# Routing a grouped feed-forward inside the loop of the attention ahead of it, with expert slots handed out in pages

**Trace summary.** One profiled execution on the slowest core, in us unless ns is written; L12 is line 12 of the kernel. 1 busy time (PEld: TensorE's weight loads), 2 busy tenths in 40 slices (PEclk: granted clock), 3 DMA queues, 4 the chain that ended last, 5 costly groups with the idle time before them and its releaser, 6 DMA issues. The chain is left out here.

```text
span 2996.9 us, 51610 instructions
## 1 busy us (share of the span) xinstructions
PE 2436.3 (81%) x15726; PEld 2188.4 (73%) x15726; DVE 1812.2 (60%) x4175; ACT 1156.4 (39%) x2459; POOL 1433.2 (48%) x1351
## 2 busy tenths in 40 slices
PE   4799999999999999609600699999967888849999
PEld 4699999999998989508500588888866766628887
DVE  3677777777777776586830355555546666555555
ACT  2344444444444444203100466666642222223332
POOL 0323322332232222107877788888867777513333
PEclk8899999999999999859855799999988778769999
DMA  2211111112111120103225799999974444320001
GB/s 78 81 62 58 58 58 61 58 61 75 62 58 59 63 75 26 54 1 130 97 100 164 230 301 297 298 299 299 296 223 128 126 127 131 98 67 17 11 10 50
DMA packets 263759, 340.53 MB, mean 114 GB/s; under 512 B 41740, under 2 KB 214632, under 8 KB 263688
## 3 DMA queue, kind: packets, MB, share of 16 engines
q1 hardware_dynamic: 230850, 272.81, 29.2%
q0 software_dynamic: 23040, 58.75, 6.4%
q10 hardware_dynamic: 9798, 8.08, 0.9%
HBM read 199.22 MB, written 136.55 MB: 112 GB/s over the span
## 5 line engine op out<-in xcount | busy, mean ns | idle before, releaser
L1759 POOL TENSOR_TENSOR r_w_lo<-r_w_raw,r_w_hi 128x768 fp32r<-128x768 f32 x176 | 325.0, 1847 | 103.6 <-ACT r_w_hi L1778 102.4
L477 ACT ACTIVATE probs<-score_ps,nmax 128x487 f32<-128x487 f32 x224 | 149.7, 668 | 513.0 <-DVE nmax L582 513.0
L1796 DVE TENSOR_TENSOR r_xT_lo<-r_turn_ps,r_xT_hi 128x512 fp32r<-128x512 f32 x176 | 121.8, 692 | 323.5 <-ACT r_xT_hi L1773 323.5
L2118 POOL DMA_INDIRECT slots_in<-g_z_now,g_slot_now x224 | 241.7, 1079 | 157.7 <-DMA g_slot_now<-g_slot 89.7
L1426 POOL DMA_INDIRECT c_got<-slots_out,c_slot x256 | 251.6, 983 | 77.0 <-issue 68.1
L1818 PE MATMUL r_turn_ps<-g_ident,r_rows 128*128 128x128 f32 x704 | 107.1, 275 | 197.7 <-DMA r_rows<-slots_in 197.7
L1778 ACT ACTIVATE r_w_hi<-r_w_raw 128x768 fp32r<-128x768 f32 x176 | 148.6, 845 | 294.8 <-DMA r_w_raw<-in_L_ffn_packed 294.4
L1818 PEld LDWEIGHTS r_turn_ps<-g_ident,r_rows 128*128 128x128 f32 x704 | 82.0, 142 | 198.6 <-DMA r_rows<-slots_in 198.5
L74 PE MATMUL r_up_ps<-r_xT_hi,r_w_hi 128*128 128x256 f32 x704 | 200.6, 285 | 1.1 <-POOL r_w_lo L1759 1.1
L76 PE MATMUL r_up_ps<-r_xT_hi,r_w_lo 128*128 128x256 f32 x704 | 200.4, 285 | 0.0
L75 PE MATMUL r_up_ps<-r_xT_lo,r_w_hi 128*128 128x256 f32 x704 | 200.3, 285 | 0.0
(11 more groups left out here) (349 smaller groups left out, 8226.5 us busy)
## 6 DMA issues: line engine op xcount, KB each, us to landing
r_w_raw<-in_L_ffn_packed SPq DMA_DIRECT2D x176, 384.0 KB, 4.1
slots_in<-zeros SPq DMA_DIRECT2D x32, 1408.0 KB, 9.5
r_rows<-slots_in SPq DMA_DIRECT2D x176, 256.0 KB, 4.3
slots_out<-r_y SPq DMA_DIRECT2D x176, 256.0 KB, 4.3
ctx_raw<-in_ctx SPq DMA_DIRECT2D x32, 375.0 KB
c_cT<-in_ctx_T SPq DMA_DIRECT2D x32, 368.0 KB, 3.3
c_got<-slots_out,c_slot POOLq DMA_INDIRECT x256, 2.7
L_w_raw<-in_L_ffn_packed SPq DMA_DIRECT2D x10, 384.0 KB, 3.1
```

Source lines behind the costliest of these rows:

```text
L477: nc.scalar.activation(probs[n][:, :], score_ps[:, n, 0:KEYS], ACT.Exp, bias=nmax[:, n:n + 1], accum_out=rowsum[:, n:n + 1]).then_inc(exp_ ...
L1759: nc.gpsimd.tensor_tensor(lo[:, :], buf(w_raw, d)[:, :], hi[:, :].bitcast(F32), SUB).then_inc(w_done, 1)
L1796: nc.vector.tensor_tensor(lo[:, :], turn_ps[:, a.off % 2, :], hi[:, :].bitcast(F32), SUB).then_inc(x_done, 1)
L2118: nc.gpsimd.indirect_dma_start(out=xs, out_offset=bass.IndirectOffsetOnAxis(ap=slot_now[n][:, k:k + 1], axis=0), in_=z_now[n][:, :], in_of ...
```

**Old kernel.**

| | before |
|---|---|
| time, median of 3 runs | 3003.01 us (3000.8 to 3003.53) |
| the profiled execution: time, span | 2998.6 us, 2996.9 us |
| PE busy | 2436.3 us (81%) |
| VectorE (DVE) busy | 1812.2 us (60%) |
| ScalarE (ACT) busy | 1156.4 us (39%) |
| GpSimd (POOL) busy | 1433.2 us (48%) |

**Computes.**

```python
def _L0_xattn_ref(x, latents, ...):
    xn = _layernorm(x, gamma_media, beta_media); ln = _layernorm(latents, gamma_lat, beta_lat)
    q = ln @ Wq + bq
    k, v = split(concatenate([xn, ln], axis=1) @ Wkv + bkv)
    out = softmax(q * DH ** -0.5 @ k.T) @ v          # per head
    return out @ Wo + bo

def _route(xf, router_w, e_bias):                    # 64 experts in 8 groups, top 8 of the best 4 groups
    scores = sigmoid(xf @ router_w.T); sb = scores + e_bias
    grp = top_k(sb.reshape(S, G, epg), K // TG)[0].sum(-1)
    emask = members of the top_k(grp, TG) groups
    topk_idx = top_k(where(emask, sb, -inf), K)[1]
    w = take_along_axis(scores, topk_idx); w = w / (w.sum(-1) + 1e-20)

def _L0_ffn_ref(x, ...):
    shared = silu(xf @ sh_gate_w) * (xf @ sh_up_w) @ sh_down_w
    routed = sum over the 8 chosen experts of w * (silu(row @ gate_w[e]) * (row @ up_w[e]) @ down_w[e])
    return shared + routed

x = x + tanh(g_xattn[0]) * _L0_xattn_ref(ctx, _layernorm(x), ...)
x = x + tanh(g_ffn[0]) * _L0_ffn_ref(_layernorm(x), ...)
```

**Change tried.** The first feed-forward's layer norm, router, choice of experts and writing of slots move into the attention's loop. Two steps after a batch is scored its output row is normalised (`row_stats`, `row_shift`, ScalarE), four steps after it TensorE turns a pair of batches and forms logits, five steps after it VectorE chooses experts (`choose`), six steps after it TensorE counts with two small triangular products and VectorE hands out slots (`place`, `number`), and seven steps after it GpSimd scatters the rows. Since counts of later batches aren't known yet, an expert gets a new page of 256 slots when it has filled its last one. The pipeline runs six steps longer. The zeroing of the slot memory is issued in eight parts ahead of the loop. The feed-forward then loads the turned rows, splits them, maps pages to experts, and runs the shared experts with the weight and activation splits on GpSimd. In the attention, the function that normalises the probabilities has a new name and the same body.

```diff
--- before.py
+++ after.py
+def attention_pipeline(eng, nb, step, last):
 
 
     def known(n):
-        step(n % 2, *(Batch(0, n + k) if 0 <= n + k < nb else None for k in (0, -1, 1, 2, 3)))
-    for n in range(-3, 2):
+        step(n % 2, lambda k: Batch(0, n + k) if 0 <= n + k < nb else None)
+    for n in range(-3, 10):
         known(n)
-    with eng.Fori(0, (nb - 6) // 2) as i:
-        for off in (2, 3):
-            step(off % 2, *(Batch(i, off + k) for k in (0, -1, 1, 2, 3)))
-    for n in range(nb - 4, nb + 1):
+    with eng.Fori(0, (nb - 4 - 10) // 2) as i:
+        for off in (10, 11):
+            step(off % 2, lambda k: Batch(i, off + k))
+    for n in range(nb - 4, nb + last):
         known(n)
...
+                    if odd and near(-5) is not None:
+                        pair = near(-5)
+                        wait_apart(sp, zT_done, pair.pair(1, 1), sp_passed)
+                        sp.dma_start(zT_rows[:, :, bass.ds(pair.count(Q), Q2)], zT[:, :, :]).then_inc(zT_stored, 16)
+                    if odd and v is not None:
+                        wait_apart(sp, route, v.pair(LINKS, LINKS), sp_passed)
+                        sp.dma_start(page_ends[bass.ds(v.pair(1), 1), :], ends[0:1, :]).then_inc(pages_stored, 16)
+                        with nc.allow_non_contiguous_dma(reason="eight numbers to a row"):
+                            for dst, src in ((slots_out, slot), (weights_out, slot_weight)):
+                                sp.dma_start(dst[at(v, 2), :, :].rearrange("a q k -> q a k"), src[:, :, :]).then_inc(slots_stored, 16)
+                    if w is not None:
+                        p = w.parity
+                        if not w.first(2):
+                            wait_apart(sp, sent[p], w.uses() * TOP, sp_passed)
+                        wait_apart(sp, z_stored[p], w.uses(1), sp_passed)
+                        sp.dma_start(z_now[p][:, :], z_rows[at(w), :, :].rearrange("a q d -> q (a d)")).then_inc(z_back[p], 16)
+                    if u is not None:
+                        wait_apart(sp, z_done, u.count(1, 1), sp_passed)
+                        sp.dma_start(z_rows[at(u), :, :].rearrange("a q d -> q (a d)"), z[:, u.parity, :]).then_inc(z_stored[u.parity], 16)
                     if s is not None:
-                        share = zeroed.shape[0] // NB
-                        sp.dma_start(zeroed.rearrange("(b k p) d -> b p k d", b=NB, p=128)[at(s), :, :, :].rearrange("a p k d -> p (a k) d"),
-                                     zeros[:, :].unsqueeze(1).broadcast_to([128, share // 128, D])).then_inc(zeros_out, 16)
                         if not s.first(2):
-                            sp.wait_ge(stored[s.parity], s.uses())
+                            wait_apart(sp, stored[s.parity], s.uses(), sp_passed)
                         sp.dma_start(x_res[s.parity][:, :], x[at(s), :, :].rearrange("a q d -> q (a d)")
                                      ).then_inc(res_in[s.parity], 16)
-                    if odd and e is not None:
-                        load_latents(e, e.first(1))
-
-                sp.wait_ge(zeros_ready, 1)
-                attention_pipeline(sp, NB, step)
-                sp.wait_ge(zeros_out, 16 * NB)
+
+                attention_pipeline(sp, NB, step, TAIL)
...
+                def scatter(v, start, stop):
+                    p = v.parity
+                    if start == 0:
+                        if v.first(1):
+                            pool.wait_ge(zeros_out, 16 * ZERO_PARTS)
+                        wait_apart(pool, route, v.pair(LINKS, LINKS), pool_passed)
+                        wait_apart(pool, z_back[p], v.uses(1), pool_passed)
+                    for k in range(start, stop):
+                        nc.gpsimd.indirect_dma_start(out=zeroed, out_offset=bass.IndirectOffsetOnAxis(ap=slot[:, p, k:k + 1], axis=0),
+                                                     in_=z_now[p][:, :], in_offset=None).then_inc(sent[p], 16)
+
+                def row_rstd(u):
+                    wait_apart(pool, f_bn, u.count(1, 1), pool_passed)
+                    nc.gpsimd.tensor_scalar(f_eps[:, :], f_mv[:, 1:2], LN_EPS, None, ADD).then_inc(f_eps_done, 1)
+                    pool.wait_ge(f_eps_done, u.count(1, 1))
+                    nc.gpsimd.tensor_tensor(f_rstd[:, :], f_eps[:, :], half[0:Q, 0:1], ALU.pow).then_inc(f_rstd_done, 1)
...
+                    turned, chooses = (None, near(-5)) if odd else (near(-4), None)
+                    if chooses is not None:
+                        act.wait_ge(logits_mm, chooses.pair(1, 1))
+                        if not chooses.first(2):
+                            act.wait_ge(route, chooses.pair(LINKS, SPLIT - LINKS))
+                        nc.scalar.activation(score[:, :, :], logit_ps, ACT.Exp, scale=-1.0).then_inc(odds_done, 1)
...
+                        if r == 5 and turned is not None:
+                            act.wait_ge(zT_mm, turned.pair(1, 1))
+                            if not turned.first(2):
+                                act.wait_ge(logits_mm, turned.pair(1))
+                                act.wait_ge(zT_stored, turned.pair(16))
+                            nc.scalar.activation(zT[:, :, :], zT_ps, ACT.Copy).then_inc(zT_done, 1)
+                        if r == 6 and u is not None:
+                            act.wait_ge(f_shift_done, u.count(1, 1))
+                            if not u.first(2):
+                                act.wait_ge(zT_mm, u.pair(1))
+                                act.wait_ge(z_stored[u.parity], u.uses())
+                            nc.scalar.activation(z[:, u.parity, :], x_res[u.parity][:, :], ACT.Identity, bias=f_shift[:, 0:1],
+                                                 scale=f_rstd[:, 0:1]).then_inc(z_done, 1)
...
+                act.wait_ge(zeros_ready, 1)
+                share = zeroed.shape[0] // ZERO_PARTS
+                for part in range(ZERO_PARTS):
+                    act.dma_start(zeroed[part * share:(part + 1) * share, :].rearrange("(k p) d -> p k d", p=128),
+                                  zeros[:, :].unsqueeze(1).broadcast_to([128, share // 128, D])).then_inc(zeros_out, 16)
+                attention_pipeline(act, NB, step, TAIL)
...
-                def norm_probs(b, r):
+                def inverse(b, r):
...
+                def row_stats(u):
+                    dve.wait_ge(out_done, u.count(1, 1))
+                    V.bn_stats(f_stats[:, :], x_res[u.parity][:, :]).then_inc(f_raw, 1)
+                    if not u.first(1):
+                        wait_apart(dve, f_shift_done, u.count(1), dve_passed)
+                    wait_apart(dve, f_raw, u.count(1, 1), dve_passed)
+                    V.bn_aggr(f_mv[:, :], f_stats[:, :]).then_inc(f_bn, 1)
+
+                def row_shift(u):
+                    dve.wait_ge(f_rstd_done, u.count(1, 1))
+                    if not u.first(1):
+                        dve.wait_ge(z_done, u.count(1))
+                    V.scalar_tensor_tensor(out=f_shift[:, :], in0=f_mv[:, 0:1], scalar=-1.0, in1=f_rstd[:, :], op0=MUL, op1=MUL
+                                           ).then_inc(f_shift_done, 1)
...
+                def choose(pair, r, links):
+
+                    if r == 0:
+                        dve.wait_ge(odds_done, pair.pair(1, 1))
+                        links.done(V.tensor_scalar(score[:, :, :], score[:, :, :], 1.0, None, ADD))
+                        links.after()
+                        links.done(V.reciprocal(score[:, :, :], score[:, :, :]))
+                        links.after()
+                        links.done(V.tensor_tensor(biased[:, :, :], score[:, :, :], both(ebias), ADD))
+                    if r == 1:
+                        links.after()
+                        links.done(V.tensor_reduce(flat(top1), groups(biased), AX.X, ALU.max))
+                        links.after()
+                        links.done(V.tensor_tensor(groups(work), groups(biased), flat(top1).unsqueeze(2).broadcast_to(GROUPS), ALU.is_equal))
+                        links.after()
+                        links.done(V.tensor_reduce(flat(count), groups(work), AX.X, ADD))
+                        links.after()
+                        links.done(V.scalar_tensor_tensor(out=work[:, :, :], in0=work[:, :, :], scalar=-FAR, in1=biased[:, :, :], op0=MUL, op1=ADD))
+                        links.after()
+                        links.done(V.tensor_reduce(flat(top2), groups(work), AX.X, ALU.max))
+                    if r == 2:
+                        links.after()
+                        links.done(V.tensor_scalar(count[:, :, :], count[:, :, :], 1.5, -FAR, ALU.is_lt, MUL))
+                        links.after()
...
+                        links.done(V.tensor_tensor(chosen[:, :, :], work[:, :, :], biased[:, :, :], ALU.not_equal))
+                        assert links.n == CHOSEN
...
+                def place(pair, r, links):
+
+                    if r == 1:
```

(151 more changed lines are left out.)

433 lines of the change are left out of this document (213 added, 220 removed).

**Estimate beforehand.** It took TensorE's two waits after the attention as the time to win and VectorE as bounding the loop's even step: 245 - 105 - 50 = 90 us gained, so 2910 us, 2845 to 2985 in 8 cases of 10.

**Effect.** The edit cost 6.8% of the run time.

| | before | after |
|---|---|---|
| time, median | 3003.27 us (4 runs, 3000.8 to 3004.27) | 3206.06 us (4 runs, 3203.99 to 3216.74) |
| ratio, 95% interval | | 1.0684 [1.0659, 1.0708] |
| the profiled execution: time, span | 2998.6 us, 2996.9 us | 3216.74 us, 3214.6 us |
| TensorE clock, mean of the span | 0.906 | 0.896 |

The kernel became 203 us slower. The profiled execution after is the slowest of its four, so what is read from the two traces adds up to 217.7 us.

The account below looks back on a forecast made before the run.

Parts of the forecast that it names:

- the loading: Between attention and shared experts: the first wait shrinks to loading and splitting the turned rows, estimated at 40 us.
- these two holes: TensorE's waits after the attention, about 120 and 165 us; closing nearly all but the loading gains 245 us.
- the six steps added at the pipeline's end: After the loop: chains of VectorE and scatters with no main work, about 8 us each, costing 50 us.
- the second hole: TensorE's wait for GpSimd's slot writes, from about 1475 to past 1640 us: about 165 us, nearly all removed.
- VectorE's new operations: In the attention's loop: 18 us more a pair, filling VectorE to 70 of 72 us.
- the even step: In the attention's loop: short on TensorE, it becomes bound by VectorE; included in 6.5 us a pair, 105 us.
- TensorE's own new work: In the attention's loop: 2 us of new TensorE work, included in 6.5 us a pair, 105 us over 16 pairs.
- The strongest way to the other side: In the loop, VectorE delays row maxima and normalisations: a pair grows 16 us, end about 3065 us; slower overall had 0.10.
- The chance of 0.10 for slower: Whole kernel: slower 0.10, against 0.86 for faster by over 0.2% and 0.04 for within it.

**Why the prediction was wrong.**

It forecast 2910 us, a gain of 90; measured were 3206.06 us, 203 slower than the 3003.27 before. The main cause is that a pair of batches in the attention's loop took 89.3 us instead of 68.6, 321 us in all where the prediction allowed 105; another 95 us were lost at the start, which the prediction put at nothing.

**The gain came out right, by luck.** Behind the attention, TensorE used to stand still twice: for the loading, turning and choosing of experts, and then for the slot writes. The prediction put closing these two holes, less the six steps added at the pipeline's end, at 195 us. From the attention's last output row to the first routed turn the kernel took 441.7 us before and 245.7 after, 196.0 less. The terms were off, and cancelled: the second hole had been 196 us long, not 165, since TensorE's last wait there ended at 1670 and not just past 1640, and about 8 us of it are left; the six added steps took 71 us, not 50; the loading 43, not 40.

**The step that failed is the one that took VectorE as a load.** The prediction added VectorE's new operations up, found that they filled a pair without overflowing it, and allowed 6.5 us a pair, 105 us, for the even step and for TensorE's own new work. The pair went from 68.6 to 89.3 us, and 31 steps from 1063.5 to 1384.5. The load was right: VectorE is busy for 65.8 us a pair (368 of 500 us at 89.3 us a pair) against 49.2 before, 16.6 more, where 18 were forecast. But 66 us of work would have fitted into the old pair of 68.6, and step by step it nearly fits too: taken from one step's first row maximum to the next one's (mean of eight of either kind), VectorE has 32.1 us of work in an even step, which took 31.1 before and 41.9 after, and 37.4 in an odd one, which took 39.3 and then 53.5. In the pair that came out VectorE idles for a quarter of the time. What stretched the pair is that TensorE, VectorE and ScalarE each work through their instructions in the kernel's order, and the new chain passes from one to the other at points where TensorE has nothing else in hand. TensorE's idle time grew from 1.2 to 16.2 us a pair, and its busy time from 67.4 to 73.1. Some 2 us of the latter are the new matmuls, as forecast: with VectorE's routing operations left out and the wait for the turned rows mended, TensorE is busy for 69.6 us a pair at a granted clock of 1.00, the 2.4 GHz level. Most of the rest goes with the clock: with the gaps its mean from 500 to 1000 us fell from 1.00 to 0.95, and the first score product's matmul went from 425 to 444 ns.

Three of these waits were tried. ScalarE's exponentials had to wait until VectorE had read the same buffer sixteen times, at the end of the step before, and TensorE's next products waited for them: with another buffer the kernel took 3162.25 us, 44 less. The logits were issued right behind the turn of the rows, while ScalarE's copy of those rows stood behind the exponential of a score tile: with the logits one tile later it took 3166.97 us, 39 less. The third is VectorE's own: its routing operations stand ahead of the normalising that TensorE's next turn waits for (5.7 us a pair), and ahead of the split that TensorE's next products wait for (1.5). With the zeroing and the two waits mended and all else left in, the kernel took 3031.00 us and a pair 83.2; with the zeroing and the wait for the turned rows mended and the routing operations replaced by one-column fills it took 2900.09, in one run, and a pair 75.1. That 131 us, 8.1 us a pair, is what VectorE's operations still cost when the other waits are gone. Of the 20.7 us, then, 6.1 are the two waits through ScalarE and 8.1 VectorE's operations (the first to within 0.7 us, since the profiled execution after was 11 us above its median). The 6.5 that are left are 2.2 of new matmuls and 4.3 of TensorE's waits, which are then 5.5 us in all, 3.5 of them for probabilities; how much of these the fills themselves cause isn't known.

**The start was not in the sum at all.** The diff showed the zeroing issued in eight parts ahead of the loop in ScalarE's stream; the prediction said nothing of it. ScalarE was held for 108.7 us by these eight issues, TensorE waited 95.2 us for a split whose first half is the ScalarE operation right behind them, and the first output row came 95.1 us later. With one part a step it came at 165.7 us, as before, and the kernel took 3114.89 us, 91 less. The same bytes were written, so the hold of the engine cost the time and not the traffic.

**The strongest way to the other side was the right family, and too small.** The prediction's rival had VectorE, in program order, delay maxima and normalisations, with 16 us a pair and an end of 3065 us. The pair grew by 20.7. VectorE's operations in order are the largest single part of that, 8.1 us with the other waits gone; the waits that pass through ScalarE weren't named, nor was the start. The chance of 0.10 for slower was low for a loop in which TensorE had 1.2 us of slack a pair and a chain through three engines was put into it.

**What stays open.** VectorE's remaining 8.1 us aren't a full engine: with the zeroing and the two waits mended it is busy 311 of 400 us. So the place of its operations in each score tile is the likely cause, but moving them without shortening them wasn't tried. Nor were VectorE's waits for GpSimd and at the loop's top, which the last section shows.

**What to carry to other kernels.**

When work moves into a loop where one engine has no slack, a sum of busy times isn't enough, even where it is right: follow each new value from engine to engine and ask what stands ahead of it in program order, and what the full engine has in hand meanwhile. A buffer that is read late and written early cost 44 us here and a consumer placed right behind its producer 39, and each was mended by a few lines. Price DMA issues too, by the engine whose stream they stand in: bulk writes with no hurry belong in pieces between other work.

**What the hardware showed that had not been expected.**

**ScalarE was held by DMA issues that followed each other closely.** Eight issues of 5632 KB in a row took 108.7 us, while DMA moved 387 GB/s; at that rate a part lasts 14.9 us (5.77 MB / 387 GB/s), so by this estimate seven of the eight had to be nearly written before the engine was let go. Spread over steps, six of the eight took 0.4 to 0.5 us.

**A VectorE operation waited for two GpSimd operations in a row.** The operation that masks the groups took some 2571 ns in twelve of its sixteen calls, and 291 in its shortest. The instructions of VectorE and of GpSimd in order of time, from 1066 to 1070 us after:

```profile
1066.52 2.58 DVE L816 SCALAR_TENSOR_TENSOR e_work<-e_count,e_biased 112x128 f32<-112x128 f32 x1
```

```profile
1066.40 0.74 POOL L562 TENSOR_TENSOR xn_lo<-ln,xn_hi 112x256 fp32r<-112x256 f32 x1 [2.13 <-ACT xn_hi L581]
1067.11 1.83 POOL L570 TENSOR_TENSOR xn_lo<-xn,xn_hi 125x768 fp32r<-125x768 f32 x1
```

It began 0.1 us behind the first of GpSimd's two splits, and ended 0.2 us after the second (at 1069.10 against 1068.94): 2.3 us a pair that the price of the operation doesn't show. The normalising meets the same, up to 3027 ns against a median of 474, in the kernel before too. The Trainium skill, "SBUF — State Buffer", section "Who interferes with whom", says that VectorE and GpSimd share a pair of ports, and that the later of the two waits until the first has finished. The trace agrees, with 2.58 us in place of 0.29, and shows more: VectorE, already waiting, waited for GpSimd's next operation as well. Beside GpSimd's indirect DMAs, 0.95 us each, two-input operations kept their 0.29 us.

**VectorE paused at the top of the loop.** At each of the eight times that the loop goes back to its start, VectorE waited 2.3 to 2.9 us for nothing that the profile shows; from 500 to 1000 us after:

```profile
DVE rinv L724 <- issue: 10.0, 4, 2.9
```

The steps written out ahead of the loop and behind it have no such wait, nor has the kernel before. With the routing operations replaced by fills it stayed, 2.3 to 2.6 us. Its cause, and what it costs TensorE, weren't tried.
